# TensorE's items dealt over the steps by a table, and the row sums of layer 1 computed by column groups

**Trace summary.** One profiled execution on the slowest core, in us unless ns is written; L12 is line 12 of the kernel. 1 busy time (PEld: TensorE's weight loads), 2 busy tenths in 40 slices (PEclk: granted clock), 3 DMA queues, 4 the chain that ended last, 5 costly groups with the idle time before them and its releaser, 6 DMA issues.

```text
span 2079.9 us, 49656 instructions
## 1 busy us (share of the span) xinstructions
PE 1952.3 (94%) x18240; PEld 1256.6 (60%) x18240; DVE 1834.6 (88%) x3992; ACT 1660.9 (80%) x4215; POOL 912.6 (44%) x1115
## 2 busy tenths in 40 slices
PE   5999999999999999998999999999999999999995
PEld 3666566666656666555666666666666666666663
DVE  5999999999999999997988988898889988898873
ACT  4898888989889998888877777787777777777771
POOL 6365655555555655533434332442334332342321
PEclk9999999999999999998999999999999999999997
DMA  3888978988788988887878778787788778787675
GB/s 128 199 206 220 239 205 219 236 227 222 206 215 220 236 218 220 230 215 198 210 199 221 179 185 201 185 212 185 178 202 217 183 185 203 179 218 185 161 182 134
DMA packets 105105, 419.04 MB, mean 201 GB/s; under 512 B 27216, under 2 KB 30800, under 8 KB 104864
## 3 DMA queue, kind: packets, MB, share of 16 engines
q1 hardware_dynamic: 77920, 307.60, 60.0%
q0 software_dynamic: 26944, 108.27, 19.0%
HBM read 88.61 MB, written 25.17 MB: 55 GB/s over the span
## 4 chain that ended last, share of the span: by engine, by line
PE 43%; DVE 13%; ACT 12%; DMA 10%; issue 9%; POOL 9%; SPq 4%; DVEq 0%; POOLq 0%; ACTq 0%
PE ring L241 11%; PE sc L219 9%; PE out L292 8%; ACT s L458 7%; DVE s L340 7%; PE ring L266 7%; DMA bias<-in_adj 5%; DVE pt L353 5%; DMA pk<-pt 4%; PE ring L248 4%; SPq L180 4%; ACT pl L480 3%; POOL mask L595 2%; PE ring L230 2%; POOL bias L599 2%
## 5 line engine op out<-in xcount | busy, mean ns | idle before, releaser
L458 ACT ACTIVATE s<-s,nmax 128x512 f32<-128x512 f32 x1536 | 1095.2, 728 | 271.7 <-DVE nmax L340 271.3
L340 DVE CUSTOM_DVE_ANT_0 s<-sc,bias 128x512 f32<-128x512 f32 x1536 | 968.5, 687 | 75.8 <-PE sc L219 55.4
L353 DVE STREAM_TRANSPOSE pt<-s 128x2048 f32<-128x2048 f32 x288 | 664.0, 2306 | 0.3 <-issue 0.3
L219 PE MATMUL sc<-k,q 32*128 32x512 f32 x3072 | 444.8, 648 | 54.8 <-DVE nmax L340 46.2
L292 PE MATMUL out<-pk,v 128*32 128x192 f32 x6144 | 297.2, 335 | 30.4 <-DMA pk<-pt 30.4
L458 ACT ACTIVATION_READ_ACCUMULATOR s<-s,nmax 128x1 f32 x1536 | 314.6, 205 | 0.0
L292 PEld LDWEIGHTS out<-pk,v 128*32 128x32 f32 x6144 | 182.7, 111 | 180.1 <-issue 95.8
L248 PE MATMUL ring<-wv,hT 128*128 128x384 f32 x1152 | 236.5, 350 | 0.0
L241 PE MATMUL ring<-hT,wq 128*128 128x512 f32 x864 | 230.4, 411 | 1.5 <-DVE hT L366 1.5
L241 PE MATMUL ring<-hT,wk 128*128 128x512 f32 x864 | 227.5, 407 | 0.9 <-ACT q L490 0.9
L219 PEld LDWEIGHTS sc<-k,q 32*128 32x128 f32 x3072 | 122.8, 185 | 166.5 <-DVE nmax L340 91.7
(11 more groups left out here) (82 smaller groups left out, 1889.3 us busy)
## 6 DMA issues: line engine op xcount, KB each, us to landing
pk<-pt SPq DMA_DIRECT2D x1536, 192.0 KB, 5.4
bias<-in_adj POOLq DMA_DIRECT2D x32, 1024.0 KB, 11.8
res<-in_x POOLq DMA_DIRECT2D x16, 768.0 KB, 14.7
x_between<-res POOLq DMA_DIRECT2D x16, 768.0 KB, 8.6
xin<-x_between POOLq DMA_DIRECT2D x16, 768.0 KB, 9.9
res<-x_between POOLq DMA_DIRECT2D x16, 768.0 KB, 10.1
out_x<-res POOLq DMA_DIRECT2D x16, 768.0 KB, 7.6
xin<-in_x POOLq DMA_DIRECT2D x15, 768.0 KB, 7.9
```

Source lines behind the costliest of these rows:

```text
L219: mm = nc.tensor.matmul(m.sc[:, j, :], m.q[rows, s % 2, P * t:P * (t + 1)], m.k[rows, s % 2, :], start=True, stop=True)
L340: nc.vector.tensor_tensor_reduce(out=m.s[:, t % 2, j, :], in0=m.sc[:, j, :], in1=m.bias[g % 2][:, t, :], scale=s_scale[layer], scalar=3.0e ...
L353: nc.vector.transpose(out=to, in_=m.s[:, t % 2].rearrange("p j (i a e) -> p (j i) a e", a=QUADS, e=HD)).then_inc(turned, 1)
L458: nc.scalar.activation(tile, tile, ACT.Exp, bias=m.nmax[s % 2][:, t, j:j + 1], scale=-1.0, accum_out=m.sums[s % 2][:, t, j:j + 1]).then_in ...
```

**Starting point.**

| | before |
|---|---|
| median of 3 runs | 2078.54 us |
| profiled execution, its own time | 2081.65 us |
| span of that profile | 2079.9 us |
| TensorE (PE) busy | 1952.3 us, 94% |
| VectorE (DVE) busy | 1834.6 us, 88% |
| ScalarE (ACT) busy | 1660.9 us, 80% |
| GpSimd (POOL) busy | 912.6 us, 44% |
| mean granted TensorE clock | 0.985 |

**Computes.**

```python
# layer 0, on h = max(layernorm(x), 0); q, k, v = h @ W + b, split into 12 heads
scores = einsum('bhqd,bhkd->bhqk', q, k) / sqrt(32) + beta * adj
scores = where(adj > 0, scores, -9e15)
x = x + einsum('bhqk,bhkd->bhqd', softmax(scores), v)
# layer 1, on h = max(layernorm(x), 0); q = h @ Wq.T, k = h @ Wk.T, v = h @ Wv.T + bv
scores = einsum('bqhd,bkhd->bhqk', q, k) * 384**-0.5 + (adj + adj)
scores = where(any(scores != 0, axis=-1), scores, -inf)      # a row of zeros gives zeros
x = x + einsum('bhqk,bkhd->bqhd', nan_to_num(softmax(scores)), v) @ Wo.T + bo
```

**Modification.** The places of all items of TensorE, the parts of the product with v among them, come from a table: a number for each item, whose floor is the step (counted from the graph's first; negative numbers lie in the graph before, numbers from 12 on in the graph after) and whose fraction is the order in the step.

```diff
+PLACES = ({
+    "hT": (-4.50, -4.40, -4.30),
+    "qk": (-2.90, -1.90, 1.10, 2.10, 4.27, 6.10),
+    "v": (-3.50, -0.50, 0.50, 3.50),
+    "tp": (3.31, 3.32, 3.33, 3.34, 7.31, 7.32, 7.33, 7.34, 11.31, 11.32, 11.33, 11.34),
+    "pv": (5.20, 6.20, 8.20, 9.20, 10.20, 12.20, 13.20, 14.20, 16.20),
+    "post": (17.50, 17.60, 18.50, 20.60),
+}, {
+    "hT": (-4.50, -4.40, -4.30),
+    "qk": (-2.90, -1.90, 1.10, 2.10, 4.74, 6.10),
+    "v": (-2.50, -0.50, 0.47, 3.50),
+    "sums": (0.40, 4.40, 9.40),
+    "zero": (2.53, 6.40, 10.40),
+    "tp": (3.31, 3.32, 3.33, 3.34, 7.31, 7.32, 7.33, 7.34, 11.31, 11.32, 11.33, 11.34),
+    "pv": (5.20, 6.70, 8.32, 9.20, 10.70, 12.32, 13.20, 14.70, 16.32),
+    "spread": (7.30, 12.30, 16.61),
+    "post": (17.50, 17.60, 18.50, 20.50),
+})
```

```diff
+                if kind == "sums":
+                    at = (g + i) % 2
+                    pe.wait_ge(ksum_done, nth("sums", g, i))
+                    for t in range(NT):
+                        mm = nc.tensor.matmul(to[HD * t:HD * (t + 1), 0:P], m.ksum[:, at, :], m.q[:, at, P * t:P * (t + 1)], start=True, stop=True)
                 if kind == "zero":
-                    at = (g + i) % 2
-                    pe.wait_ge(ksum_done, nth("zero", g, i))
-                    for t in range(NT):
-                        mm = nc.tensor.matmul(to[:, HC * t:HC * (t + 1)], m.q[:, at, P * t:P * (t + 1)], m.ksum[:, at, :], start=True, stop=True)
+                    pe.wait_ge(done["sums"], nth("sums", g, i))
+                    mm = nc.tensor.transpose(to[:, 0:P], m.headsum[:], m.ident[:])
...
                 for x in in_step(g, c, t):
-                    if x[0] == "qk":
-                        item(*x)
-                if pv_in_step(g, c, t):
-                    pv(*pv_in_step(g, c, t))
-                for x in in_step(g, c, t):
-                    if x[0] != "qk":
-                        item(*x)
+                    item(*x)
...
+                if kind == "sums":
+                    act.wait_ge(ready["sums"], nth("sums", g, i))
+                    if nth("sums", g, i) > 1:
+                        act.wait_ge(ready["zero"], nth("zero", g, i) - 1)
+                    nc.scalar.activation(m.headsum[:], frm[:, 0:P], ACT.Copy).then_inc(done["sums"], 1)
...
                     if layer_of(g - 1) == 0:
-                        for i in {(1, 3): (0, 1), (2, 1) if layer else (2, 0): (2, 3)}.get((c, t), ()):
-                            add_residual(g - 1, i)
-                    if (c, t) == ((2, 2) if layer else (2, 1)):
+                        for i in range(NT):
+                            if number(g, c, t) == step_of("post", g - 1, i) + 2:
+                                add_residual(g - 1, i)
+                    if number(g, c, t) == step_of("post", g - 1, NT - 1) + (2 if layer_of(g - 1) else 3):
                         store(g - 1)
```

More of the change, by code:

```diff
@@ L1 @@
+import math
 from contextlib import ExitStack
@@ L40, in chunk @@
     return s // DT, s % DT
-def in_step(g, c, t):
[L45 to L78, removed]
@@ L81, in exists @@
-def exists(kind, g, i):
-    return 0 <= g < GRAPHS and (layer_of(g) == 1 or kind not in ("zero", "spread"))
-def step_before(g, c, t):
[L87 to L99, removed]
@@ L100 @@
-CLOSING = [("spread", GRAPHS - 1, DT - 1)] + [("post", GRAPHS - 1, i) for i in range(NT)]
+PLACES = ({
[16 more added lines that the diff above has]
+})
@@ new lines, with place, step_of @@
+OUT_STEP = (9, 9)
+def place(kind, g, i):
+    return NT * STEPS * g + PLACES[layer_of(g)][kind][i]
+def step_of(kind, g, i):
+    return math.floor(place(kind, g, i))
+ITEMS = sorted(((place(kind, g, i), (kind, g, i)) for g in range(GRAPHS) for kind in PLACES[layer_of(g)]
+                for i in range(len(PLACES[layer_of(g)][kind]))), key=lambda x: x[0])
+IN_STEP = {}
+for at, x in ITEMS:
+    IN_STEP.setdefault(math.floor(at), []).append(x)
+OPENING = [x for kind in ("hT", "qk", "v") for at, x in ITEMS if at < 0 and x[0] == kind]
@@ L103, in ring_places, with number @@
+CLOSING = [x for at, x in ITEMS if at >= GRAPHS * STEPS * NT]
+def number(g, c, t):
+    return (DT * g + c) * NT + t
+def in_step(g, c, t):
+    return IN_STEP.get(number(g, c, t), [])
+def step_before(g, c, t):
+    n = number(g, c, t) - 1
+    return IN_STEP.get(n, []) if n >= 0 else []
 def ring_places():
-    steps = [x for g in range(GRAPHS) for c in range(STEPS) for t in range(NT) for x in in_step(g, c, t)]
     slot, replaces, held = {}, {}, [None] * RING
-    for n, x in enumerate(OPENING + steps + CLOSING):
+    ringed = [x for x in OPENING + [x for at, x in ITEMS if at >= 0] if x[0] != "pv"]
+    for n, x in enumerate(ringed):
@@ L125, in two_layers @@
     m = mem
-    per_graph = {"qk": 2 * DT, "hT": DT, "v": NT, "post": NT, "zero": DT, "spread": DT, "tp": HC * DT}
+    per_graph = {"qk": 2 * DT, "hT": DT, "v": NT, "post": NT, "sums": DT, "zero": DT, "spread": DT, "tp": HC * DT}
     x_in, x_out = (x, x1), (x1, out)
@@ L153, in nth, with leaving @@
         def nth(kind, g, i):
-            return per_graph[kind] * (g - B if kind in ("zero", "spread") else g) + i + 1
+            return per_graph[kind] * (g - B if kind in ("sums", "zero", "spread") else g) + i + 1
         def tokens(dram):
             return dram.rearrange("(t p) n -> p t n", p=P)
+        def leaving(g, c, t):
+            back = [(chunk(s), number(g, c, t) - NT * s) for s in range(max(DT * g + c - 3, 0), DT * g + c + 1)]
+            return [out for out, n in back if n == OUT_STEP[layer_of(out[0])]]
         def steps():
@@ L222, in item @@
             def item(kind, g, i):
+                if kind == "pv":
+                    pv(g, i // PARTS, i % PARTS)
+                    return
                 to = m.ring[:, slot[kind, g, i], :]
@@ L299, in _ @@
             for g, c, t in steps():
-                n = (DT * g + c) * NT + t + 1
+                n = number(g, c, t) + 1
                 if n < GRAPHS * DT * NT:
@@ L303, in _ @@
                 for x in in_step(g, c, t):
-                    if x[0] == "qk":
-                        item(*x)
-                if pv_in_step(g, c, t):
-                    pv(*pv_in_step(g, c, t))
-                for x in in_step(g, c, t):
-                    if x[0] != "qk":
-                        item(*x)
-            pv(GRAPHS - 1, DT - 2, HALVES)
-            pv(GRAPHS - 1, DT - 1, 0)
+                    item(*x)
             for x in CLOSING:
-                if x[0] == "post" and x[2] == 0:
-                    pv(GRAPHS - 1, DT - 1, 1)
-                    pv(GRAPHS - 1, DT - 1, 2)
                 item(*x)
@@ L374, in item @@
                     dve.wait_ge(ready["zero"], nth("zero", g, i))
-                    nc.vector.tensor_tensor(m.rowsum[(g + i) % 2][:], frm[:, 0:UNITS].rearrange("p (t j) -> p t j", t=NT),
+                    nc.vector.tensor_tensor(m.rowsum[(g + i) % 2][:], frm[:, 0:P].rearrange("p (t j) -> p t j", t=NT)[:, :, 0:HC],
                                             m.biassum[:].to_broadcast([P, NT, HC]), ALU.add).then_inc(done["zero"], 1)
@@ L426, in _ @@
                 scores(g, c, t)
-                if t == 1 and s >= 2 and layer_of(chunk(s - 2)[0]):
-                    scale_out(*chunk(s - 2))
+                for out in leaving(g, c, t):
+                    if layer_of(out[0]):
+                        scale_out(*out)
                 if t == 0 and s:
@@ L444, in _ @@
             recip(GRAPHS - 1, DT - 1)
-            scale_out(GRAPHS - 1, DT - 2)
-            scale_out(GRAPHS - 1, DT - 1)
+            for c in range(DT):
+                if number(GRAPHS - 1, c, OUT_STEP[1]) >= GRAPHS * DT * NT:
+                    scale_out(GRAPHS - 1, c)
             for x in CLOSING:
@@ L518, in copy_out @@
             def copy_out(g, c):
+                if c == 0 and g:
+                    act.wait_ge(ready["post"], nth("post", g - 1, NT - 1))
                 act.wait_ge(pv_ready, PARTS * (DT * g + c + 1))
@@ L530, in _ @@
                 for j in range(HC):
-                    if t == 1 and j == 1 and s >= 2 and layer_of(chunk(s - 2)[0]) == 0:
-                        copy_out(*chunk(s - 2))
+                    if j == 1:
+                        for out in leaving(g, c, t):
+                            if layer_of(out[0]) == 0:
+                                copy_out(*out)
                     if j == (3, 2, 2, 1)[t]:
@@ L672, in keep @@
                                         wide(m.mz[:]), ALU.mult).then_inc(recip_done, 1)
-            v_adds = ({(0, 0): (0, 1), (0, 1): (0, 2), (1, 0): (0, 3), (2, 1): (1, 0)},
-                      {(0, 0): (0, 1), (0, 2): (0, 2), (1, 0): (0, 3), (2, 2): (1, 0)})
             load_adj(0)
@@ L687, in _ @@
             nc.gpsimd.affine_select(out=m.headmask[:], in_=m.headmask[:], compare_op=ALU.is_ge, fill=0.0, base=0,
-                                    pattern=[[-HD, HC]], channel_multiplier=1).then_inc(ident_cleared, 1)
```

(24 more changed lines are left out.)

**Outcome.** The edit saved 2.4% of the run time.

The changed kernel took 2029.21 us (median of 4 runs, 2025.65 to 2030.38), the kernel before 2079.06 us beside it. The ratio is 0.9763, 95% interval 0.9736 to 0.9789: about 50 us less.

What follows compares the result with a forecast made beforehand. TensorE was taken to bound layer 1, and TensorE and VectorE both nearly to bind in layer 0. 2078.5 less 27 (row sums), 6 (table in layer 1) and 2 (layer 0) gave about 2043 us, range 2022 to 2064.

Steps and rivals of the forecast that it cites:

- Row sums: Layer 1: the new form frees 0.62 us of TensorE time a chunk, about 30 us over 48 chunks, 27 after costs.
- The table in layer 1: Filling light first steps and emptying the heavy sixth saves 6 us of TensorE's about 20 us waiting for VectorE.
- Layer 0: One projection moves a step earlier and one output item two steps later; 2 us saved.
- its share of layer 1: VectorE's busy share in layer 1 rises from 89% to about 91%, which leaves room.
- The way to a slower kernel: About 1 us of wait in each of layer 1's 48 chunks gives about 2095 us; slower by over 0.5%: chance 0.03.
- the ring of three buffers: Holds two items for each chunk's row sums, the second waiting for ScalarE's copy; feared wait about 1 us a chunk.
- the later store: Layer 0: the store, now later, can hold up GpSimd; part of the feared slower case of about 2095 us.

**Why the prediction was right in its range and wrong in its parts.**

The forecast was 2043 us (2022 to 2064) and faster with a chance of 0.90. Measured were 2029.2 us against 2079.1 us before.

The main cause of the 50 us is the table in layer 1. With the table alone, and the row sums still in their old form, the kernel took 2048.0 us, 33 us less than the kernel before beside it. TensorE was busy 98% of layer 1, but it ran in steps whose ends VectorE could set. A step opens with the scores for the next one, and these may start only when VectorE has read the scores before them. At the ends of steps 0, 4 and 7 of a graph's twelve TensorE had run out of work by then: it stood for 0.34, 0.34 and 0.57 us. The table fills steps 0 and 4 and lets VectorE come sooner in step 7. The new row sums give the rest, 19 us by the medians (1.22 us a graph), and only once steps 0 and 4 are filled: with two projections moved into them and nothing else of the table, the new row sums gave 19 us as well (2067.0 to 2048.1).

- Row sums. The forecast had them free 0.62 us a chunk of TensorE's busy time, 27 us after costs. This step failed, in its premise that what leaves TensorE in layer 1 shortens the kernel. With the new row sums alone, every other item in its old step, the kernel took 2080.1 us, a ratio of 0.9991. Steps 0 and 4 lasted 3.9 us with either form, and the gap at their end grew from 0.34 to 1.14 us. Once the table stood, the new form was worth 1.22 us a graph where 27 us over 16 graphs meant 1.7. The size was off too: the old form costs 0.91 us from its start to the next item's when another item follows it at once, not the 1.05 us of its busy time. The new one costs 0.33 us and about 0.2 us for the transposition, 0.53 us where 0.43 us had been read from like instructions. So a chunk gave about 0.4 us and not 0.62. Some 0.4 us a graph came back from neighbours, and 0.40 us went into a new gap: VectorE is now last once a graph.
- The table in layer 1. The forecast had it recover 6 us of the 20 us that TensorE waits there. This term was mis-sized: it is 33 us by the table alone, and 2.0 us a graph. All the gaps went (1.29 us a graph to none), and 0.7 us came from shorter slots of the same items, of which 0.28 us are the row sums'. Two moves alone, a projection into step 0 and one into step 4, took 2067.0 us, 12 us less than before.
- The order inside a step. The forecast left it out. Putting the product's part ahead of the output item again in step 6, in the changed kernel, brought the gap of 0.57 us at the end of step 7 back and cost 0.79 us a graph (2044.3 us in all). In the trace before this was to be seen: VectorE waited 1.59 us for the output item, and the chain of waits ran from it through VectorE to the next scores.
- Layer 0. The forecast had 2 us saved. The period was 59.1 us before and after. It differed between 58.7 and 59.8 us among the kernels, and by 0.8 us among three with the same table there, so nothing of this size can be seen. The new order did add waits that the forecast did not name, 300 to 900 us: TensorE waited 9.5 us for VectorE's score tiles where it had waited 4.7, and 2.8 us for ScalarE's copy of k.

```profile
PE sc L219 <- DVE nmax L340: 4.7, 14, 0.5
```

```profile
PE sc L221 <- DVE nmax L337: 9.5, 10, 1.0
...
PE sc L221 <- ACT k L495: 2.8, 11, 0.3
```

- VectorE. The forecast had its share of layer 1 rise to about 91%, which leaves room. It rose to 187.5 of 200 us, 94%, since the period fell by more than forecast. The room is nearly used up: ahead of one step of a graph TensorE waits 0.4 us.
- The way to a slower kernel. The forecast feared that the ring of three buffers or the later store would stall. From 1200 to 1900 us TensorE's only wait in the changed kernel is for VectorE's score tiles, 4.4 us. No wait for a ring buffer or for ScalarE's copy shows there; that copy took 0.27 us. In layer 0 no wait for GpSimd shows among TensorE's. The price was also added up wrongly: 48 waits of 1 us on top of 2043 us make 2091 us, not 2095.

The sum came out 14 us from the measured time by luck: an overrated row-sum term and an underrated table term partly made up for each other. The two parts are not additive: alone they saved 0 and 33 us, together 50.

**What to carry to other kernels.**

Where two engines hand one buffer back and forth in steps, read the gap at the end of each step, not the busy share of the stage: 98% busy still held three steps that another engine ended, and work taken out of two of those steps gave nothing. Fill such steps from the full ones first, then make items cheaper. Inside a step, put the item that the other engine waits for ahead of one that nobody waits for.

**What the runs showed of the hardware.**

A matmul with 4 columns passing was not cheap. Eight such instructions with 128x128 plain float32 weights took 0.91 us from start to start, 0.11 us each, as much as each of the 16 transpositions of 128 columns that take 1.83 us. The Trainium skill, "TensorEngine Tiling (Array Packing)", section "Performance Considerations", says that every matmul has a fixed overhead, so that one passing column costs as much as sixty, and names for a narrow passing operand the swap of the two operands with four column tiles. That swap is what the change does, and the trace agrees that it helps: its eight instructions take 0.33 us. The overhead is not all of it here, as the 4 columns took as long as the 128 of a transposition. The loads of these weights had a mean span of 191 ns and were busy for 30.0 of the 32.7 us of the old form's group; that they set the pace is not shown.

An item's slot depends on its neighbour. The product with pk took 1.44 us ahead of most items and 1.33 us ahead of the new sums, which use the same column tiles; the product with pl took 1.01 and 0.89 us. Two items of full-array form are like that too: the k projection took 2.29 us ahead of a column-tiled product and 2.20 us ahead of a transposition. The changed kernel's timeline shows both products:

```profile
1407.20 1.08 PE L300 MATMUL out<-pl,v 128*32 128x128 f32 x32
1408.10 0.40 PE L258 MATMUL ring<-q,ksum 128*32 128x128 f32 x8
1408.43 1.84 PE L253 MATMUL ring<-wv,hT 128*128 128x384 f32 x9
...
1421.46 1.51 PE L300 MATMUL out<-pk,v 128*32 128x192 f32 x32
1422.79 0.40 PE L258 MATMUL ring<-q,ksum 128*32 128x128 f32 x8
```

The same page of the Trainium skill says in "Key Properties" that a change of the tiling mode drains TensorE. These slots agree with that, at an estimated 0.1 us a change (1.44 less 1.33, and 1.01 less 0.89 us); no run varied the mode alone, so the cause is not shown.
